# Routing each tile inside the tile loop and scattering its rows by expert, in place of one routing stage and a gather per slot

### What does this kernel compute?

```python
def _L0_ffn_ref(x, router_w, gate_w, up_w, down_w, shared_gate_w, shared_up_w, shared_down_w):
    E, K, F_EXP, F_SHARED = (16, 2, 128, 256)
    x_flat = x.reshape(T, h)                                   # 4096 x 256
    shared_out = jax.nn.silu(x @ shared_gate_w) * (x @ shared_up_w) @ shared_down_w
    router_probs = jax.nn.softmax(x_flat @ router_w, axis=-1)
    topk_probs, topk_idx = jax.lax.top_k(router_probs, K)
    coeff = jnp.einsum('tk,tke->te', topk_probs, jax.nn.one_hot(topk_idx, E, dtype=x.dtype))
    def expert_step(acc, ws):
        g, u, d, c = ws
        inter = jax.nn.silu(x_flat @ g) * (x_flat @ u)
        return (acc + inter @ d * c[:, None], None)
    routed, _ = jax.lax.scan(expert_step, jnp.zeros((T, h)), (gate_w, up_w, down_w, coeff.T))
    return routed.reshape(b, s, h) + shared_out
...
    x = x + _L0_xattn_ref(_layernorm(x, axis=-1), ctx_1024, ...)
    x = x + _L0_attn_ref(_layernorm(x, axis=-1), ...)
    x = x + _L0_ffn_ref(_layernorm(x, axis=-1), ...)
```

### Which lines change?

- Routing moves into the tile loop: for each tile VectorE finds the two best experts, five small matmuls (`counts`) give each row its place, and GpSimd scatters the tile's rows, twice, into DRAM, where each expert has room for all 4096 rows and a tile more.
- The rows behind each expert's last are filled with zeros: eight stores of zeros into a spare area at the start, and 16 copies of 256 rows (256 KB each) from DRAM to DRAM before the last tile's scatter.
- After the loop a short table gives each slot's place and weights; the slots' rows are loaded by plain DMAs that SyncE issues at an address from a register.
- The pipeline is one step longer in front (`context_split` stays at lag 0, nearly all else moves by one), the scatter comes one step behind it, and the order of the parts on every engine is new. The loops of VectorE and GpSimd, and the expert stage of VectorE, TensorE and SyncE, are unrolled. `h` has two buffers.

```diff
...
+LAGS = 6
+LEAD = 8
...
-        h = sb("h", [P, DIM])
+        h = sb("h", [P, 2, DIM])
...
+        rows_d = nc.dram_tensor("rows_by_expert", ((E * ROOM + E * P), DIM), F32, kind="Internal").ap()
+        zeros_d = nc.dram_tensor("zeros", (2 * P, DIM), F32, kind="Internal").ap()
...
+            def clear_rows():
+
+                sp.wait_ge(setup_dve, 1)
+                sp.dma_start(zeros_d.rearrange("(p q) d -> p q d", q=2), h[:, :, :]).then_inc(zeros_out, 16)
+                for n in range(E // 2):
+                    at = E * ROOM + 2 * n * P
+                    sp.dma_start(rows_d[at:at + 2 * P, :].rearrange("(p q) d -> p q d", q=2), h[:, :, :]).then_inc(zeros_out, 16)
+
+            def pad_experts():
+
+                sp.wait_ge(zeros_out, 16 * (1 + E // 2))
+                sp.wait_ge(pads_known, 1)
+                for e in range(E):
+                    sp.reg_load(row_at[e % DEEP], pad_at[0:1, e:e + 1])
+                    at = sp.snap(row_at[e % DEEP], min_val=0, max_val=E * ROOM - 2 * P)
+                    sp.dma_start(rows_d[bass.ds(at, 2 * P), :], zeros_d[:, :]).then_inc(pads_out, 16)
...
+                if isinstance(s, int) and s == TILES - 1 + 5:
+                    pad_experts()
...
+            def load_slot(j):
+                c = j % DEEP
+                sp.wait_ge(slots_known, 1 if j < FIRST_SLOTS else 2)
+                if j >= DEEP:
+                    sp.wait_ge(ev["rows_turned"].sem, ev["rows_turned"].of(j - DEEP))
+                sp.reg_load(row_at[0], rows_at_i[0:1, j:j + 1])
+                at = sp.snap(row_at[0], min_val=0, max_val=E * ROOM + (E - 1) * P)
+                sp.dma_start(xg[:, c, :], rows_d[bass.ds(at, P), :]).then_inc(rows_in[c], 16)
+
+            def store_y(j):
+                c = j % DEEP
                 sp.wait_ge(ev["y_ready"].sem, ev["y_ready"].of(j))
-                sp.dma_start(block_of(y_t, j), y[:, c, :]).then_inc(y_out[c], 16)
-            rounds(sp, SLOTS, store_y)
+                sp.dma_start(y_d[j * P:(j + 1) * P, :], y[:, c, :]).then_inc(y_out[c], 16)
+
+            sp.wait_ge(pads_out, 16 * E)
+            for p in range(2):
+                sp.wait_ge(scattered[p], 16 * TILES)
+            for j in range(SLOTS + 2 * DEEP):
+                if j < SLOTS:
+                    load_slot(j)
+                if j >= 2 * DEEP:
+                    store_y(j - 2 * DEEP)
...
+            def counts(d, p):
+
+                claim(pe, C_USES, C_BANKS, "CNT", d)
+                pe.wait_ge(ev["sel_ready"].sem, ev["sel_ready"].of(d))
+                for k in range(2):
+                    pe.matmul(ringC[:, 0:E], before16[:, :], hot16[:, k, :], start=(k == 0), stop=False)
+                pe.matmul(ringC[:, 0:E], one_row[0:1, :], filled_to[0:1, :], start=False, stop=True)
+                for k in range(2):
+                    mm = pe.matmul(ringC[:, E:2 * E], ones16[:, :], hot16[:, k, :], start=(k == 0), stop=(k == 1))
+                mm.then_inc(full["CNT"].sem, 1)
...
-            pe.matmul(bank(0)[:, 0:TILES * E], before[:, :], sel, start=True, stop=True)
-            pe.matmul(bank(1)[:, 0:TILES * E], ones[:, :], sel, start=True, stop=True).then_inc(counted, 1)
...
-            def place(t, c, n):
-                pe.wait_ge(ev["hot_ready"].sem, ev["hot_ready"].of(t))
-                for k in range(2):
-                    q = 2 * c + k
-                    mm = pe.matmul(bank(2)[:, 0:SLOTS], at_slot[:, q, :], at_column[:, q, :], start=False, stop=False,
-                                   skip_group_check=True)
-                mm.then_inc(ev["hot_used"].sem, 1)
-            rounds(pe, TILES, place)
...
+            def routing_exponential(d, p):
+                act.wait_ge(ev["below_ready"].sem, ev["below_ready"].of(d))
+                freed(act, ev["sel_ready"], d)
+                act.activation(prob[:, :], below[:, :], ACT.Exp).then_inc(ev["prob_ready"].sem, 1)
...
+            def rows_scattered(d, p, k):
+
+                if k == 0:
+                    pool.wait_ge(ev["pos_ready"].sem, ev["pos_ready"].of(d))
+                if d == TILES - 1 and k == 0:
+                    pool.wait_ge(pads_out, 16 * E)
+                pool.indirect_dma_start(out=rows_d[:, :], out_offset=bass.IndirectOffsetOnAxis(ap=pos_u[:, 2 * d + k:2 * d + k + 1], axis=0),
+                                        in_=h[:, p, :], in_offset=None).then_inc(scattered[p], 16)
...
-            for j in range(SLOTS):
-                c = j % DEEP
-                if j >= DEEP:
-                    pool.wait_ge(rows_in[c], 16 * (j // DEEP))
-                    pool.wait_ge(ev["rows_turned"].sem, ev["rows_turned"].of(j - DEEP))
-                pool.indirect_dma_start(out=xg[:, c, :], out_offset=None, in_=rows_d[:, :],
-                                        in_offset=bass.IndirectOffsetOnAxis(ap=ids[:, j:j + 1], axis=0)).then_inc(rows_in[c], 16)
...
                     pool.indirect_dma_start(out=yg[:, c, k, :], out_offset=None, in_=y_d[:, :],
-                                            in_offset=bass.IndirectOffsetOnAxis(ap=pos_u[:, 2 * t + k:2 * t + k + 1], axis=0))\
+                                            in_offset=bass.IndirectOffsetOnAxis(ap=pos_y[:, 2 * t + k:2 * t + k + 1], axis=0))\
...
             def routing_logits(d, p):
                 dve.wait_ge(full["RT"].sem, full["RT"].of(d))
-                dve.tensor_copy(row(logits, d), bankB("RT")[:, 0:E]).then_inc(free["RT"].sem, 1)
+                freed(dve, ev["prob_ready"], d)
+                dve.tensor_reduce(top[:, :], bankB("RT")[:, 0:E], AX.X, ALU.max).then_inc(ev["top_found"].sem, 1)
+                after("top_found", d)
+                dve.tensor_scalar(below[:, :], bankB("RT")[:, 0:E], top[:, :], None, ALU.subtract).then_inc(ev["below_ready"].sem, 1)
+
+            def two_best(d, p):
+
+                dve.wait_ge(ev["prob_ready"].sem, ev["prob_ready"].of(d))
+                dve.tensor_reduce(column(total, d), prob[:, :], AX.X, ALU.add)
+                dve.max(row(best, d), prob[:, :]).then_inc(ev["ranking0"].sem, 1)
+                after("ranking0", d)
+                dve.tensor_reduce(top[:, :], prob[:, :], AX.X, ALU.max).then_inc(ev["ranking1"].sem, 1)
+                dve.max_index(best_at[:, :], row(best, d), prob[:, :]).then_inc(ev["ranking2"].sem, 1)
+                after("ranking2", d)
+                dve.tensor_reduce(best_no[:, :], best_at[:, 0:2].unsqueeze(2), AX.X, ALU.add).then_inc(ev["ranking3"].sem, 1)
+                after("ranking3", d)
+                for k in range(2):
+                    ins = dve.tensor_scalar(hot16[:, k, :], expert_no, best_no[:, k:k + 1], None, ALU.is_equal)
+                ins.then_inc(ev["sel_ready"].sem, 1)
+
+            def rows_placed(d, p):
+
+                dve.wait_ge(full["CNT"].sem, full["CNT"].of(d))
+                dve.tensor_tensor(ranked[:, :, :], hot16[:, :, :], ringC[:, 0:E].unsqueeze(1).to_broadcast([P, 2, E]), ALU.mult)\
+                    .then_inc(ev["placing0"].sem, 1)
+                after("placing0", d)
+                dve.tensor_reduce(ringC[:, 2 * E:2 * E + 2], ranked[:, :, :], AX.X, ALU.add).then_inc(ev["placing1"].sem, 1)
+                dve.tensor_tensor(filled_to[:, :], ringC[:, E:2 * E], filled_to[:, :], ALU.add).then_inc(ev["filled_ready"].sem, 1)
+                after("filled_ready", d)
+                if isinstance(d, int) and d == TILES - 2:
+                    dve.tensor_copy(pad_at[:, :], filled_to[:, :]).then_inc(pads_known, 1)
+                here = pos_u[:, 2 * d:2 * d + 2] if isinstance(d, int) else pos_u[:, bass.ds(2 * d, 2)]
+                dve.tensor_copy(here, ringC[:, 2 * E:2 * E + 2]).then_inc(ev["pos_ready"].sem, 1)
...
-            link(dve.tensor_reduce(m1, te(prob), AX.X, ALU.max))
-            link(dve.tensor_tensor(te(tmp), te(prob), by_tile(m1), ALU.is_equal))
...
+            filled, end, spare, unit = (per_expert[:, k, :] for k in range(4))
+            link(dve.tensor_tensor(end, filled_to[:, :], room_at, ALU.subtract))
+            link(dve.tensor_scalar(per_int[:, 0, :], end, P - 1.0, None, ALU.add))
             link(dve.tensor_scalar(per_int[:, 1, :], per_int[:, 0, :], 7, 7, ALU.logical_shift_right, ALU.logical_shift_left))
             link(dve.tensor_copy(filled, per_int[:, 1, :]))
-            link(dve.tensor_tensor_scan(end, ones[:, 0:E], filled, 0.0, ALU.mult, ALU.add))
-            link(dve.tensor_tensor(start, end, filled, ALU.subtract))
-            link(dve.tensor_tensor(incl, incl, cnt, ALU.subtract))
-            et = lambda v: v.rearrange("p (e t) -> p e t", e=E)
-            link(dve.tensor_tensor(et(incl), et(incl), start.unsqueeze(2).to_broadcast([P, E, TILES]), ALU.add))
-            link(dve.tensor_tensor(te(cnt), te(bank(0)[:, 0:TILES * E]), incl.rearrange("p (e t) -> p t e", e=E), ALU.add))
-            for k, hot in enumerate((first, second)):
-                link(dve.tensor_tensor(tmp, hot, cnt, ALU.mult))
```

(172 more changed lines are left out.)

280 lines of the change are left out of this document (105 added, 175 removed).

### Where does the old version spend its time?

One profiled execution on the slowest core, in us unless ns is written; L12 is line 12 of the kernel. 1 busy time (PEld: TensorE's weight loads), 2 busy tenths in 40 slices (PEclk: granted clock), 3 DMA queues, 4 the chain that ended last, 5 costly groups with the idle time before them and its releaser, 6 DMA issues.

```text
span 1504.5 us, 56188 instructions
## 1 busy us (share of the span) xinstructions
PE 1265.3 (84%) x22760; PEld 1038.9 (69%) x22761; DVE 989.1 (66%) x2206; ACT 667.6 (44%) x1234; POOL 436.5 (29%) x436
## 2 busy tenths in 40 slices
PE   4699999999999999999999999999997448999200
PEld 3577877777777787878787777878875347778100
DVE  5557777777777777777777777777764395555333
ACT  0245555555555555555555555555553101444000
POOL 1212222222222322222222222222211003555465
PEclk9889999999999999999999999999999656999655
DMA  4600000001100000010011000000100002556555
GB/s 143 192 20 24 27 27 31 27 27 34 41 27 27 27 27 27 27 31 27 27 33 41 27 27 27 27 27 27 31 10 12 12 0 67 152 152 150 144 174 167
DMA packets 67119, 80.73 MB, mean 54 GB/s; under 512 B 8176, under 2 KB 59504, under 8 KB 66928
## 3 DMA queue, kind: packets, MB, share of 16 engines
q1 hardware_dynamic: 60016, 58.84, 12.5%
q0 software_dynamic: 6912, 18.88, 5.1%
HBM read 54.62 MB, written 23.07 MB: 52 GB/s over the span
## 4 chain that ended last, share of the span: by engine, by line
PE 57%; DVE 16%; issue 12%; DMA 6%; POOL 4%; ACT 2%; SPq 2%; DVEq 0%; POOLq 0%; ACTq 0%
PE ringB L434 12%; PE ringC L445 11%; PE oA L527 5%; PE banksS L510 5%; DMA ct_in<-in_ctxT 4%; PE banksS L474 4%; DVE mx L1120 3%; PE banksS L727 3%; POOL pt L986 2%; PE ringB L608 2%; PE oA L434 2%; PE ringB L594 2%; PE banksS L700 2%; DVE mx L1166 2%; DVE sc L1172 2%
## 5 line engine op out<-in xcount | busy, mean ns | idle before, releaser
L804 ACT ACTIVATE pt<-banksS 128x1024 f32<-128x1024 f32 x128 | 127.6, 1023 | 119.4 <-PE banksS L510 112.4
L445 PE MATMUL ringC<-wx_kv,ct 128*128 128x256 f32 x512 | 159.6, 312 | 11.0 <-POOL ct_rest L951 7.4
L1120 DVE TENSOR_REDUCE mx<-banksS 128x8 f32<-128x2048 f32 x64 | 146.7, 2293 | 14.0 <-PE banksS L489 14.0
L951 POOL TENSOR_TENSOR ct_rest<-ct_in,ct 128x1024 fp32r<-128x1024 f32 x32 | 75.6, 2362 | 269.4 <-DVE ct L1064 269.4
L445 PE MATMUL ringC<-wx_kv_rest,ct 128*128 128x256 f32 x512 | 147.4, 288 | 0.0
L445 PE MATMUL ringC<-wx_kv,ct_rest 128*128 128x256 f32 x512 | 147.3, 288 | 0.0
L510 PE MATMUL banksS<-qT,kT 17*128 17x64 f32 x4096 | 133.1, 279 | 0.9 <-DVE qT L1125 0.9
L510 PEld LDWEIGHTS banksS<-qT,kT 17*128 17x128 f32 x4096 | 124.2, 192 | 8.0 <-issue 1.4
L956 POOL TENSOR_TENSOR sc<-sc,rz 128x1024 f32<-128x1024 f32 x32 | 61.0, 1905 | 195.7 <-DVE rz L1181 195.7
L445 PEld LDWEIGHTS ringC<-wx_kv,ct 128*128 128x128 f32 x512 | 99.9, 195 | 19.5 <-issue 8.5
L986 POOL DMA_INDIRECT pt<-normalised_rows,ids x80 | 75.8, 947 | 128.9 <-DVE ids L1345 70.9
(11 more groups left out here) (220 smaller groups left out, 2972.6 us busy)
## 6 DMA issues: line engine op xcount, KB each, us to landing
ct_in<-in_ctxT SPq DMA_DIRECT2D x64, 256.0 KB, 2.9
expert_rows<-kc SPq DMA_DIRECT2D x80, 128.0 KB
xt<-in_x SPq DMA_DIRECT2D x32, 128.0 KB, 2.0
normalised_rows<-h SPq DMA_DIRECT2D x32, 128.0 KB, 1.8
rows_without_experts<-base SPq DMA_DIRECT2D x32, 128.0 KB, 1.7
kT<-rows_without_experts SPq DMA_DIRECT2D x32, 128.0 KB
out<-ksq SPq DMA_DIRECT2D x32, 128.0 KB
w_down<-in_e_down SPq DMA_DIRECT2D x1, 2048.0 KB, 10.5
```

The costliest lines, as they stand in the source:

```text
L445: mm = pe.matmul(ringC[:, half * DIM:(half + 1) * DIM], left[:, p, k, j // 2, (j % 2) * P:(j % 2 + 1) * P], right[:, k, part * DIM:(part + ...
L804: act.activation(pt[:, g, :, :, :, :].rearrange("p i q c n -> p i (q c n)"), banksS[:, :, g * 256:(g + 1) * 256], ACT.Exp)\
L951: pool.tensor_tensor(ct_rest[:, p, :, :, :], ct_in[:, :, :, :], ct[:, p, :, :, :].bitcast(F32), ALU.subtract).then_inc(ev["ct_rest_ready"] ...
L1120: dve.tensor_reduce(mx[:, 2 * r:2 * r + 2, :, HD].rearrange("p q i -> p i q"), banksS[:, :, :].rearrange("p i (q m) -> p i q m", q=2), AX. ...
```

### What were the times without the change?

| | before |
|---|---|
| median of 3 timed executions | 1494.96 us |
| the profiled execution's own time | 1506.31 us |
| its span in the profile | 1504.5 us |
| PE (TensorE matmul) busy | 1265.3 us (84%) |
| DVE (VectorE) busy | 989.1 us (66%) |
| ACT (ScalarE) busy | 667.6 us (44%) |
| POOL (GpSimd) busy | 436.5 us (29%) |
| instructions | 56188 |

### What happened to the run time?

Faster: a run takes 1.3% less time than it did.

| | before | after |
|---|---|---|
| timed executions, median (lowest to highest) | 1494.62 us (1491.81 to 1497.11, 4) | 1475.40 us (1470.33 to 1478.3, 4) |
| ratio of after to before, 95% interval | | 0.9868 [0.9835, 0.9902] |
| span of the profiled execution | 1504.5 us | 1468.5 us |
| PE / DVE / ACT / POOL busy | 1265.3 / 989.1 / 667.6 / 436.5 us | 1244.5 / 1043.8 / 673.2 / 437.6 us |

A forecast was written before the change was run, and what follows sets the result against it. TensorE was taken to bound the tile loop and expert stage, with a serial chain between them. Terms of -43 (stage), -3 (clock), +10 (start) and +9 (loop) summed to -27 us, giving 1468 us, range 1438 to 1500 us.

The forecast's parts named there:

- The stage's term: Behind the loop: removing the serial routing chain brings loop end to first expert product to about 24 us, 43 us less.
- The zero copies: Before the last scatter: 16 copies moving 4.2 MB take an estimated 18 us, most of it beneath the last step.
- the mis-sized term: At the kernel's start: 2.3 MB of zeros stored ahead of the first context load cost an estimated 10 us.
- The loop's term: In the tile loop: tiny matmuls and ringC waits cost 0.4 us a tile, 13 us, less 4 paid back: +9 us.
- The room on VectorE: In the tile loop: VectorE has room for some 14 added small operations a tile, about 3 us.
- The feared wait for ringC: In the tile loop: a ringC bank waits for VectorE's placing, within 0.4 us a tile; the rival said 1.7 us.
- what the new order of the parts pays back: In the tile loop: a better order pays back 4 us of the 13 us charged; TensorE idles 13 us in 300.
- The expert stage's term: At the start of the expert stage: a warmer clock gives 3 us.
- The rival with 1522 us: In the loop: placing holds ringC or scatters delay GpSimd's key scaling, 1.7 us a tile, 54 us; chance of slower 0.18.

### Why was the prediction right: the serial stage was worth it, and larger errors at the stage and the start cancelled?

Forecast were 1468 us (1438 to 1500) and faster; measured were 1475.4 us. The sum of the forecast was -27 us, the medians give -19 us and the two comparable traces -26 us. That the sum came so near is luck: in the traces the stage gave 9 us more than forecast, the start took 16 us more, and the loop and the expert stage 5 and 1 us less. The traces flatter it too, since the one of the kernel after is of its fastest execution.

- **The main cause: the routing stage behind the loop, a serial chain on VectorE and TensorE while nothing else ran, is off the path.** From the loop's last sum to the first gate-and-up it was 65.1 us and is 13.1 us. With the stage alone left out of the kernel before (constants in place of what it computes), the time fell from 1492.7 to 1435.6 us, and no other stage grew, so that gap is what the rewrite could win.
- **The stage's term was -43 us and measured -52 us.** I gave 24 us to the last ranking, the table, the last scatter and the first load; 13 to 14 us were needed. The table itself was longer than the 6 us I gave it: 8.9 us, from 1230.96 to 1239.85 us, since four of its operations took 1.21 us each. What I had too large was the rest. The zero copies did hold the last scatter for some 2 us (places known at 1230.2 us, scatter at 1232.1 us), but that was hidden, as I had said: the first 16 slots' addresses were known at 1234.4 us and SyncE began to load at 1236.4 us, while VectorE still worked on the other 64 until 1239.9 us. What ended last was VectorE's chain: that second part of the table and, behind it, the halving of `w_down`, until 1242.1 us. TensorE waited for it.
- **The start was the mis-sized term: +10 us forecast, +26 us measured.** The zeros stored ahead of the first context, which were all of the forecast, cost 8.0 us of the start when they were moved back (with x loaded first). The step missing from the forecast was the order of two loads: x is issued behind the context load, and once, in the step that also loads 6 MB of expert weights, behind those. It was issued at 70.8 us instead of 30.2 us; VectorE, in order, stood still for 30.6 us and TensorE for 19.5 us. With x issued first the start is 20.8 us shorter and the kernel takes 1447.4 us instead of 1475.4. It takes both parts of the change: the same order of loads in the kernel before cost its start nothing (83.6 against 85.6 us), as there VectorE comes to the x behind the weights at 62.2 us instead of 47.8, and waits 3.9 us for it. The Trainium skill ("DMA: Bandwidth & Descriptors", Queues, rings and completion order) says that each DMA engine consumes a queue's descriptors in ring order. The trace fits that, though it does not show it by itself: this x landed 7.5 us after its issue, where the median is 3.5 us in the same kernel and 2.0 us in the kernel before. The larger part was the wait to be issued at all.
- **The loop's term was +9 us; +3 to +10 us were measured.** One pair of traces gives +3.7 us (2.9 us over 31 tiles, 0.8 us in the drain), but three traces of the same loop before lie 5.9 us apart, and the means of three and three give +6.6 us. So the 9 us are not refuted, but their reason is: with ranking, counting and placing taken out again the loop is only some 2 us shorter. The room on VectorE was there: busy 221.08 of 300 us before and 248.76 after. The feared wait for ringC did not come: TensorE's waits in the steady state of the kernel after hold none for the placing. What the rest of the 3 to 10 us comes from, and what the new order of the parts pays back, was not tried; TensorE is busy 290.17 us of 300 where it was 285.20, without shorter tiles.
- **The expert stage's term was -3 us and measured -4.2 us, for another reason.** I had put it down to a warmer clock at the start of the stage. There was none: both kernels come to the stage at half of the full clock (0.50), and both need 6.0 us from the first gate-and-up to the first copy of a result. The gain is in every slot: the copies come every 1.632 us after and every 1.683 us before ((1377.0 - 1249.7) / 78 and (1403.3 - 1272.0) / 78), and 80 times 0.05 us is the 4 us. I had said too that TensorE bounds the stage (39.12 of 40 us), so that plain loads could shorten only its start. That is not refuted: in the second trace of the kernel before TensorE is busy for 40.00 of 40 us. There its gate-and-ups start at 1300.65, 1302.31, 1303.94, 1305.57, 1307.35, 1309.00, 1310.62, 1312.25 and 1314.04 us, so three steps of 1.62 to 1.66 us and then one of 1.78 or 1.79; in the kernel after every step is 1.62 or 1.63 us. TensorE's loop in the kernel before has four slots a pass, and the change unrolled it, so the lost time points to the loop more than to the gathers. Neither was put back alone, and the cause is not shown.
- **The rival with 1522 us**, that placing or scatters hold the loop by 1.7 us a tile, did not happen. That size was not absurd: in the kernel before, moving the load of x behind the context alone costs 1.7 us a tile and 57 us in all, since there VectorE reads x in the middle of the step.
- **Ten microseconds of the first comparison were nobody's.** The profiled execution of before had a last stage of 98.4 us, a second one 87.9 us, and the kernel after 88.0 us. The traces alone would have shown -36 us.

### What carries over to other kernels?

A serial stage behind a saturated loop was worth nearly its whole length here (52 of 65 us), and small dependent operations moved into the loop cost nearly nothing, as their engine had room (3 us a tile on VectorE for some 2 us of the whole kernel). When a rewrite adds a pipeline step or reorders loads, go through the issuing engine's order once for the steady state and once for the step that carries the big one-time loads, and set beside it when the engine that reads the small load comes to it: one 128 KB load cost 20.8 us, more than all the new work in the loop. And take a second trace of the kernel before, before explaining a stage by the first, and a third before explaining a few microseconds.

### What did the runs show of the hardware that was not expected?

Two one-hot operations of 16 elements (`hot`) are VectorE's costliest new work. The last tile's pair, with GpSimd idle, took 0.37 us; in the loop a pair takes about 2.5 us, tile after tile. VectorE's timeline of the kernel after, in the loop and at its end:

```profile
413.27 2.56 DVE L1277 TENSOR_SCALAR hot<-numbers,best_no 128x16 bf16<-128x16 f32 x2
...
1228.28 0.37 DVE L1277 TENSOR_SCALAR hot<-numbers,best_no 128x16 bf16<-128x16 f32 x2
```

GpSimd's timeline of the same stretch:

```profile
412.21 2.57 POOL L995 TENSOR_TENSOR ct_rest<-ct_in,ct 128x1024 fp32r<-128x1024 f32 x1
414.75 1.05 POOL L1006 TENSOR_TENSOR kn<-kc,rr 128x512 f32<-128x512 f32 x1
415.96 1.01 POOL L1017 DMA_INDIRECT rows_by_expert<-h,pos_u  x1 [0.16 <-issue]
```

The pair ends at 415.83 us, with GpSimd's second product (415.80 us), and ahead of the scatter. In the steps around 309 and 517 us, too, the pair ends within 0.05 us of that product. The Trainium skill ("SBUF — State Buffer", SBUF: two separate sides) describes a port pair that VectorE's two-port modes and GpSimd hold in turn, each for a whole instruction; the trace agrees with that in its times, but does not show in which mode these operations ran. It shows the wait as busy time of the VectorE operation, not as idle time. It costs 2.2 us of VectorE in this step and, since the loop is only some 2 us shorter with ranking, counting and placing left out, almost none of the kernel's time. The scatter itself, with a median of 1015 ns against 947 ns for the gathers, and 2.5 us to landing, was not held up to speak of. What these operations would cost as other instructions was not tried.
